# Layer 0 of an attention and feed-forward kernel: the second head pair's PV and output matmuls in the next iteration

### What does this kernel compute?

```python
q = (query @ wq).reshape(bs, s, 32, 128).transpose(0, 2, 1, 3)
k = (key @ wk).reshape(bs, s, 8, 128).transpose(0, 2, 1, 3)
v = (value @ wv).reshape(bs, s, 8, 128).transpose(0, 2, 1, 3)
q, k = _rope(q), _rope(k)          # x * cos + rotate_half(x) * sin
scores = einsum('bhgqd,bhkd->bhgqk', q.reshape(bs, 8, 4, s, 128), k) / sqrt(128)
w = softmax(where(mask, scores, -1e9))
out = einsum('bhgqk,bhkd->bhgqd', w, v)
out = out.transpose(...).reshape(bs, s, 32 * 128) @ wo
x = x + out                        # query is layernorm(x), key and value are ctx
```

### What was edited?

For layer 0 a new class lists the steps. The second pair's PV and outputs (`PV 1`, `O 1`) of an iteration stand in heads 0 and 1 of the next one, and after the last iteration in a block of their own ("end"). The first pair's outputs are split: four in head 2, four in head 3. Both value projections stand in head 0, and the value transposes in head 1. All scores, masks and exponentials of a head (`start`) stand ahead of its projections, and the low parts of the last head's transposes ahead of the next iteration's first exponentials. The first iteration is taken out of the hardware loop. The values go to two row buffers and two transpose banks instead of one of each; the weights O0 and O1 are loaded at other places in the list. VectorE still does both halves' D, A and H. Core of the diff:

```diff
+    def steps(self, j, kind):
+        if kind == "end":
+            return [] if j else ([("I", "O1", 0), ("L", 3, 0), ("L", 3, 1)] + [("PV", 1, n) for n in range(4)]
+                                 + [("O", 1, b) for b in range(B)])
...
+        start = s[0] + m[0] + s[1] + m[1] + low + e[0] + n[0] + e[1] + n[1]
+        q = tagged("Q", (j + 1) % 4)
+        d, a, h = ([[(x, unit[0], 0)] for unit in q] for x in "DAH")
+        end = t[0] + t[1]
+        if j == 0:
+            v = tagged("V", 0)
+            pv = [[] if opening else [("PV", 1, x)] for x in range(4)]
+            return (item["O1"] + start + q[0] + d[0] + pv[0] + pv[1] + q[1] + d[1] + a[0] + pv[2] + pv[3] + h[0]
+                    + a[1] + v[0] + h[1] + v[1] + item["QA"] + end)
+        if j == 1:
+            w = tagged("W", 0)
+            o = [[] if opening else [("O", 1, b)] for b in range(B)]
+            return (item["KV"] + start + q[0] + d[0] + w[0] + w[1] + q[1] + d[1] + a[0] + o[0] + o[1] + h[0]
+                    + a[1] + o[2] + o[3] + h[1] + o[4] + o[5] + o[6] + o[7] + end)
+        o = tagged("O", 0, B)
+        if j == 2:
+            pv = tagged("PV", 0, 4)
+            return (item["O0"] + start + q[0] + d[0] + pv[0] + pv[1] + q[1] + d[1] + a[0] + pv[2] + pv[3] + h[0]
+                    + a[1] + o[0] + h[1] + o[1] + o[2] + o[3] + end)
+        if closing:
+            return start + o[4] + o[5] + o[6] + o[7] + end
...
+        return (item["QB"] + start + k[0] + kd[0] + k[1] + kd[1] + ka[0] + kh[0] + ka[1] + kh[1]
+                + q[0] + d[0] + q[1] + d[1] + a[0] + o[4] + o[5] + h[0] + a[1] + o[6] + h[1] + o[7] + end)
...
-            scores = s[0] + m[0] + s[1] + m[1] + low
-            if j < 3:
-                before = (item["O0"], item["QA"], item["KV"])[j]
-                after = (v[:1], v[1:], pv[0])[j]
-                return (before + scores + e[0] + n[0] + q[:1] + d[:1] + w[max(j - 1, 0):j] + e[1] + n[1] + a[:1]
-                        + q[1:] + d[1:] + h[:1] + a[1:] + h[1:] + after + t)
-            return (item["QB"] + scores + o[0][:2] + e[0] + n[0] + o[0][2:3] + e[1] + n[1] + o[0][3:]
-                    + item["O1"] + t + k_next[:1] + d[:1] + k_next[1:] + d[1:2] + a[:1] + h[:1]
-                    + q_next[:1] + d[2:3] + pv[1][:2] + a[1:2] + h[1:2] + pv[1][2:] + a[2:3] + h[2:3]
-                    + q_next[1:] + d[3:] + o[1][:2] + a[3:] + h[3:] + o[1][2:])
```

More of the change, by code:

```diff
@@ L26, with tagged, __init__, kind @@
 ITEM = 1024
+def tagged(kind, j, n=2):
+    return [[(kind, j, u)] for u in range(n)]
+class Grouped:
+    def __init__(self, name, iters, ring_base, soft_base, item_base):
+        self.name, self.iters, self.heads, self.shared_kv, self.rope = name, iters, 4, True, True
+        self.v_cols, self.v_units = HD, 2
+        self.first = [("K", 0, 0), ("K", 0, 1), ("Q", 0, 0), ("Q", 0, 1)]
+        self.early = ["KV", "QA", "QB"]
+        self.items = ["QA", "KV", "O0", "QB", "O1"]
+        self.ring_base, self.soft_base, self.item_base = ring_base, soft_base, item_base
+        self.loop_ring, self.loop_item = ring_base + 4, item_base + len(self.early)
+        self.kinds = ("first", "mid", "last", "end")
+        self.times = {"first": 1, "mid": iters - 2, "last": 1, "end": 1}
+        self.tokens = {k: [t for j in range(self.heads) for t in self.steps(j, k)] for k in self.kinds}
+        self.ring_end = self.loop_ring + self.total(("K", "Q", "V", "PV", "O"))
+        self.soft_end = soft_base + 2 * self.heads * iters
+        self.item_end = self.loop_item + self.total(("I",))
+    def steps(self, j, kind):
+        if kind == "end":
+            return [] if j else ([("I", "O1", 0), ("L", 3, 0), ("L", 3, 1)] + [("PV", 1, n) for n in range(4)]
+                                 + [("O", 1, b) for b in range(B)])
+        opening, closing = kind == "first", kind == "last"
+        s, m, e, n, t = (tagged(x, j) for x in "SMENT")
+        low = [] if opening and j == 0 else [("L", (j - 1) % 4, u) for u in range(2)]
+        item = {x: [] if opening and x == "O1" or closing and x[0] != "O" else [("I", x, 0)]
+                for x in ("O0", "O1", "QA", "QB", "KV")}
+        start = s[0] + m[0] + s[1] + m[1] + low + e[0] + n[0] + e[1] + n[1]
[19 more added lines that the diff above has]
+            return start + o[4] + o[5] + o[6] + o[7] + end
+        k = tagged("K", 0)
+        kd, ka, kh = ([[(x, unit[0], 0)] for unit in k] for x in "DAH")
+        return (item["QB"] + start + k[0] + kd[0] + k[1] + kd[1] + ka[0] + kh[0] + ka[1] + kh[1]
+                + q[0] + d[0] + q[1] + d[1] + a[0] + o[4] + o[5] + h[0] + a[1] + o[6] + h[1] + o[7] + end)
+    def kind(self, i):
+        if not isinstance(i, int):
+            return "mid"
+        return {0: "first", self.iters - 1: "last", self.iters: "end"}[i]
+    def total(self, names, until=None):
+        kinds = self.kinds if until is None else self.kinds[:self.kinds.index(until)]
+        return sum(self.times[k] * len([t for t in self.tokens[k] if t[0] in names]) for k in kinds)
+    def count(self, i, names, token, start):
+        k = self.kind(i)
+        mine = [t for t in self.tokens[k] if t[0] in names]
+        at = start + self.total(names, k) + (0 if token is None else mine.index(token) + 1)
+        return at if isinstance(i, int) else i * len(mine) + at
+    def ring(self, i, unit):
+        return self.count(i, ("K", "Q", "V", "PV", "O"), unit, self.loop_ring)
+    def bank(self, unit):
+        mine = [t for t in self.tokens["mid"] if t[0] in ("K", "Q", "V", "PV", "O")]
+        return (self.loop_ring + self.total(("K", "Q", "V", "PV", "O"), "mid") + mine.index(unit)) % 4
+    def soft(self, i, j, u, back=0):
+        at = self.soft_base + 2 * j + u + 1 - 8 * back
+        return i * 8 + at if isinstance(i, int) else i * 8 + (at + 8)
+    def item(self, i, name):
+        return self.count(i, ("I",), name and ("I", name, 0), self.loop_item)
@@ L29, with __init__ @@
 class Layer:
[L37 to L40, removed]
+    def __init__(self, name, iters, heads, ring_base, soft_base, item_base, slots):
+        self.name, self.iters, self.heads, self.shared_kv = name, iters, heads, False
+        self.rope = False
+        self.v_cols = heads * HD
@@ L141 @@
 ITEMS = TAIL_ITEM + 1
-assert FFN_RING % 4 == 0 and L1.ring_base % 4 == 0 and len(L0.units) % 4 == 0 and len(L1.units) % 4 == 0
+L0_RING = len([t for t in L0.tokens["mid"] if t[0] in ("K", "Q", "V", "PV", "O")])
+assert FFN_RING % 4 == 0 and L1.ring_base % 4 == 0 and L0_RING % 4 == 0 and len(L1.units) % 4 == 0
+L0_SLOTS = [0, 1, 2, 0, 1]
 def slot_plan():
-    slot = [0, 1, 0] + L0.slots * (L0.iters - 1) + [2, 1]
+    slot = [0, 1, 0] + [2, 1, 0, 2] + L0_SLOTS * (L0.iters - 2) + [0, 2] + [1]
     slot += [0, 1] * (len(FFN_ITEMS) // 2)
@@ L162 @@
 assert len(SLOT) == ITEMS and all(SLOT[n] != SLOT[n - 1] for n in range(1, ITEMS))
-ROPE_ITER = len([n for n in L0.units if n[0] in "KQ"])
-ROPE_ALL = len([n for n in L0.units if n[0] in "KQ"]) * L0.iters
+ROPE_ITER = len([t for t in L0.tokens["mid"] if t[0] in "KQ"])
+ROPE_ALL = len(L0.first) + L0.total(("K", "Q"))
 def numbered(names):
@@ L377, in rope_count @@
         def rope_count(layer, i, unit):
-            order = [n for n in layer.units if n[0] in "KQ"]
             if i is None:
                 return layer.first.index(unit) + 1
-            return i * len(order) + (len(layer.first) + order.index(unit) + 1)
+            return layer.count(i, ("K", "Q"), unit, len(layer.first))
         def hi_count(layer, i, unit):
-            order = layer.high
             base = 0 if layer is L0 else HI_L1
@@ L389, in hi_count @@
                 return base + layer.first.index(unit) + 1
+            if layer is L0:
+                return layer.count(i, ("K", "Q", "PV"), unit, len(layer.first))
+            order = layer.high
             k = order.index(unit)
@@ L424, in freed_by @@
                 if name == "O1":
-                    return layer.ring(i, ("O", 0, B - 1))
-                return layer.ring(i, ("O", 1, B - 1), back=1) if not isinstance(i, int) else layer.ring(i - 1, ("O", 1, B - 1))
+                    return layer.ring(i, None)
+                return None if layer.kind(i) == "first" else layer.ring(i, ("O", 1, B - 1))
             if name == "QA":
@@ L438, in item_plan @@
                 return n, SLOT[n - 1], 16 * loads(n - 1)
+            if layer is L0:
+                k = [t[1] for t in layer.tokens["mid"] if t[0] == "I"].index(name)
+                at = layer.loop_item + layer.total(("I",), "mid") + k
+                return n, SLOT[at], i * (16 * L0_SLOTS.count(SLOT[at])) + 16 * loads(at)
             k = layer.items.index(name)
@@ L444, in loop @@
         def loop(eng, layer, body):
+            if layer is L0:
+                body(0, False)
+                with eng.Fori(0, layer.iters - 2) as i:
+                    body(i, False)
+                body(layer.iters - 1, True)
+                body(layer.iters, True)
```

(139 more changed lines are left out.)

81 lines of the change are left out of this document (20 added, 61 removed).

### Where does the old version spend its time?

How to read it: one execution, slowest core, us unless ns; L and a number is a source line. 1 busy time by engine, 2 the same in 40 slices (tenths; PEclk the granted TensorE clock), 3 DMA queues, 4 the chain that set the end, 5 groups by cost and what they waited for, 6 DMA issues and landing times.

```text
span 1798.5 us, 27104 instructions
## 1 busy us (share of the span) xinstructions
PE 1674.2 (93%) x9066; PEld 1434.9 (80%) x9066; DVE 1201.0 (67%) x2033; ACT 801.6 (45%) x2080; POOL 667.3 (37%) x443
## 2 busy tenths in 40 slices
PE   4898989898989899897899999999999999999977
PEld 3787878787878788676688888888888888888854
DVE  7676868676767776867565655566555565655567
ACT  4444444444444444332344544444544544544432
POOL 3334343434343433455323323423433433432323
PEclk9798989898989898999799999999999999999977
DMA  5100010101010100111011111111111111101001
GB/s 178 36 24 35 23 35 23 35 23 35 23 35 23 35 24 12 47 30 50 26 37 50 38 36 50 38 36 50 38 36 50 38 36 50 40 34 50 24 1 47
DMA packets 27133, 68.85 MB, mean 38 GB/s; under 512 B 4224, under 2 KB 9920, under 8 KB 27104
## 3 DMA queue, kind: packets, MB, share of 16 engines
q1 hardware_dynamic: 26816, 68.29, 11.2%
q10 hardware_dynamic: 288, 0.20, 0.0%
HBM read 66.37 MB, written 2.10 MB: 38 GB/s over the span
## 4 chain that ended last, share of the span: by engine, by line
PE 51%; DVE 2%; POOL 2%; ACT 1%; issue 0%; DVEq 0%
PE ring L820 20%; PE ring L835 10%; PE ring L847 10%; PE ring L919 2%; PE scores L877 2%; PE turned L900 2%; PE ring L1076 1%; PE ring L921 1%; PE scores L879 1%; PE ring L1098 0%; PE ring L1151 0%; POOL prod L1771 0%; POOL PVO L1776 0%; DVE prod L1237 0%; POOL xs L1751 0%
## 5 line engine op out<-in xcount | busy, mean ns | idle before, releaser
L1682 POOL TENSOR_TENSOR probs<-probs,rsum 128x512 f32<-128x512 f32 x128 | 144.3, 1130 | 629.4 <-DVE rsum L1353 453.4
L621 ACT ACTIVATE probs<-probs,nmax 128x128 f32<-128x128 f32 x512 | 199.1, 390 | 373.5 <-DVE nmax L1343 373.3
L847 PE MATMUL ring<-wO_hi,PVO 128*128 128x512 f32 x1024 | 324.8, 393 | 0.0
L1359 DVE TENSOR_TENSOR xs<-ring,xs 128x512 f32<-128x512 f32 x256 | 171.9, 685 | 87.3 <-PE ring L847 85.8
L847 PEld LDWEIGHTS ring<-wO_hi,PVO 128*128 128x128 f32 x1024 | 192.9, 188 | 44.2 <-DVE prod L1286 1.6
L847 PE MATMUL ring<-wO_lo,PVO 128*128 128x512 f32 x512 | 200.0, 391 | 0.0
L867 PE MATMUL scores<-KT,QT_hi 128*128 128x128 f32 x512 | 106.3, 309 | 54.0 <-DVE QT_lo L1308 54.0
L835 PE MATMUL ring<-wKV_hi,cT_hi 128*128 128x256 f32 x512 | 149.7, 292 | 0.0
L1677 POOL TENSOR_TENSOR rot<-rot,table 128x512 f32<-128x512 f32 x80 | 103.5, 1294 | 113.4 <-ACT rot L601 113.4
L835 PE MATMUL ring<-wKV_hi,cT_lo 128*128 128x256 f32 x512 | 145.5, 284 | 0.0
L835 PE MATMUL ring<-wKV_lo,cT_hi 128*128 128x256 f32 x512 | 145.3, 284 | 0.0
(11 more groups left out here) (264 smaller groups left out, 4409.1 us busy)
## 6 DMA issues: line engine op xcount, KB each, us to landing
raw<-in_stream SPq DMA_DIRECT2D x111, 512.0 KB, 3.3
xs<-in_x SPq DMA_DIRECT2D x2, 1024.0 KB, 9.6
table<-in_position_bias SPq DMA_DIRECT2D x32, 64.0 KB, 1.8
out<-xs SPq DMA_DIRECT2D x8, 256.0 KB, 2.1
rot<-in_ctx_t SPq DMA_DIRECT2D x1, 512.0 KB, 8.2
prod<-in_ctx_t SPq DMA_DIRECT2D x1, 512.0 KB, 9.0
neg<-in_ctx_t SPq DMA_DIRECT2D x1, 512.0 KB, 9.2
raw<-in_ctx_t SPq DMA_DIRECT2D x1, 512.0 KB, 10.0
```

The lines of the kernel that those rows point to most:

```text
L621: ins = act.activation(p, p, ACT.Exp, bias=nmax[:, u, t:t + 1], accum_out=ssum[:, u, t:t + 1])
L847: mm = pe.matmul(bank[:], OT[a][:, h, b * S:(b + 1) * S], W["O"][e][:, h * D:(h + 1) * D], start=(h == 0 and k == 0), stop=(h == 1 and k = ...
L1359: dve.tensor_tensor(xs[:, b, :], ring[ring_bank(layer, i, unit)][:], xs[:, b, :], ALU.add).then_inc(ring_freed, 1)
L1682: pool.tensor_tensor(p, p, rsum[:, u, :].rearrange("p (b a) -> p b a", a=1).to_broadcast([128, 4, S]), ALU.mult).then_inc(p_ready, 1)
```

### How fast was the old version?

| what | before |
|---|---|
| time, median of 3 runs (lowest to highest) | 1792.65 us (1792.55 to 1796.66) |
| span of the profiled execution | 1798.5 us |
| TensorE busy | 1674.2 us (93%) |
| VectorE busy | 1201.0 us (67%) |
| ScalarE busy | 801.6 us (45%) |
| GpSimd busy | 667.3 us (37%) |
| mean granted clock of TensorE | 0.946 |

### What was predicted before the run?

TensorE was taken to bound layer 0, with breaks. Waits of 6.0 us plus clock of 5.9 us, less about 1 us overlap, gave 11 us; eight times that less 10 us is some 80 us, so 1710 us, between 1688 and 1745.

### Did it help?

New time over old: 0.9506, so faster.

The changed kernel took 1705.25 us (median of 4 runs, 1701.7 to 1707.35) against 1792.6 us before (4 runs, 1792.28 to 1796.66). That is 87.4 us less. The ratio, taken from the means of the runs, is 0.9506, with a 95% interval of 0.949 to 0.9521. The profiled execution of the changed kernel took 1707.35 us, with a span of 1705.4 us.

The account below looks back on a forecast made before the run.

Parts of the forecast that it names:

- Waits of 6.0 us an iteration: Layer 0, seven of eight iterations: TensorE's 42 waits for rotated queries, 42.2 us in all, filled by the moved matmuls.
- A clock worth up to 5.9 us an iteration, with 1 us of overlap: Layer 0: TensorE's clock falls after waits, costing 5.9 us at most an iteration; about 1 us overlaps with idle time.
- The three stretches summed for the 5.9 us: One layer 0 iteration: three 5 us stretches after TensorE waits, at clocks 0.72, 0.60 and 0.50.
- The sum, 11 us an iteration less 10 us at the ends: Layer 0: eight times 11 us saved, less 10 us for the unfilled first iteration and small new bank ring waits.
- Filler longer than the longest wait of 2.3 us is enough: Behind layer 0's second query projections: fillers of 2.7, 10.9 and 5.4 us in heads 0, 1, 2 each exceed 2.3 us.
- The way to a slower kernel: later exponentials, and waits for ring banks instead: Layer 0: rotation copies 1.6 us later, TensorE waits for ring banks; adds 50 us, 1843 us; slower given 0.04.

### Why was the prediction right?

**The main cause.** In layer 0 TensorE no longer waits for the rotated queries, and its clock no longer falls after such waits. Over seven iterations the waits fell from 42.2 to 3.3 us, the granted clock of the stretch from 90 to 660 us rose from 0.93 to 1.00, and a steady iteration from 90.1 to 76.6 us. It is the PV and output matmuls behind the query projections that do it: put ahead of the projections in the same heads, the same matmuls gave 1997.35 us, and left at the end of their own iteration, with the rest of the change kept, 1806.45 us, against 1705.25 us.

**Waits of 6.0 us an iteration would be filled.** Right: 42 waits of 42.2 us became 7 of 3.3 us, and all of layer 0 went from 54.0 to 12.8 us. The 6.0 us are a mean: before, six iterations had 6.7 us each and the last, which has no next QA and KV weights to split, 2.1 us.

**A clock worth up to 5.9 us an iteration, with 1 us of overlap.** Right in the main, and shown by a run that leaves the waits as they are: the kernel before with unused matmuls in its waits kept a clock of 1.00 and took 85.0 us an iteration instead of 90.1, which is 5.1 us. The three stretches summed for the 5.9 us were not all that ran slow: those from 346 to 351 and 356 to 361 us of the same iteration read 0.93 and 0.89, another 0.9 us at most.

**The sum, 11 us an iteration less 10 us at the ends.** Both terms were too small, and the errors cancelled in part, so that a forecast within 5 us of the measured time is partly luck. (Eight times 11 less 10 is 78, which gives 1715 us; it was rounded to 80 and 1710.) An iteration gave 13.5 us; eight times that is 108 us, and 87.4 were measured, so the first and the last iterations gave about 21 us less. The first has nothing delayed to fill with: ahead of 100 us the waits for the rotated queries were 11.8 us before and are 9.4 us after, the longest 5.5 us. The last had little to win, only 2.1 us of them before. Of the 13.5 us, 5.1 are the clock and 6.6 the waits (the trace of one iteration before has 6.7 us of waits for the rotated queries and 0.4 for a bank, after 0.5); about 2 us are left. The list of waits may hide most of that, as the end of the last matmul ahead of a wait is modelled as busy: where it has 0.81 and 2.29 us, unused matmuls held TensorE for 1.04 and 2.52 us, 0.23 us more each, or by estimate 1.4 us in six waits. The profiled execution before was also longer than any timed run (a span of 1798.5 us against at most 1797.14 us), so the traces overstate the gain a little.

**Filler longer than the longest wait of 2.3 us is enough.** The conclusion held, but the reason behind the 2.3 us was missed. The last step of the rotation on VectorE (QT_lo), 0.69 us by itself, was stretched to 2.75 us by GpSimd's split of the next weights into high and low parts, and with two of the five weight splits of an iteration (QA and KV) left out, the kernel before took 1742.44 us, 50 us less. The change cures most of this as well: with longer work behind the projection the rotation comes ahead of the split (QT_lo at 405.19 us, the split of the weights QB at 407.61 us); under the split of QA a cast still takes 1.77 us instead of 0.43 us, but no wait follows. How much of the move of the second pair's matmuls works this way was measured without the move: 1806.45 us with all splits, 1761.64 us with three of the five left out, 1705.25 us with the move. By these runs 45 of its 101 us are the collision, and 56 us are hidden rotation with the clock that falls after its waits. With the move undone, the split of the first pair's outputs undone, or the filler put ahead of the projections, the forecast fell short each time (60, 40 and at most 145 us against 101, 70 and 292 us): the traces show the collision and a low clock (0.91, 0.93 and 0.82 from 90 to 660 us) in all three, and only in the first was the collision's share measured.

**The way to a slower kernel: later exponentials, and waits for ring banks instead.** It didn't come about. After, the waits between 100 and 760 us show none for a ring bank in layer 0; before there were seven of 0.4 us. What the order of the exponentials, the second value buffers or the new place of the value projections cost or give by themselves wasn't tried.

### What carries over to other kernels?

Where one engine waits for a chain on three others, look for work that depends on none of them and put it right behind the step that starts the chain; the same work ahead of that step didn't hide the chain here (1997 against 1705 us). Before sizing the filler, look at the durations in the chain one by one: an operation that takes four times its usual time may have met another engine, and keeping the two apart can be worth nearly as much as the filler (45 against 56 us here). A short wait of TensorE costs more than its length when the clock falls after it, so count both (6.7 us of waits and 5.1 us of clock an iteration here).

### What did the runs show of the hardware that wasn't expected?

A VectorE operation that reads two SBUF tensors (QT_lo, 0.69 us) took 2.71 to 2.83 us when it came 0.06 to 0.36 us after the start of a GpSimd operation of 2.3 to 2.5 us on SBUF tensors. It ended 0.55 us after GpSimd's operation, so most of its own work seems to have come behind it. With GpSimd's operation cut to one column (0.19 us) it took 0.69 us again. A VectorE cast from SBUF to SBUF, with one input, was stretched in the same way, from 0.43 to 2.45 us, and ended 0.28 us after GpSimd's operation. The Trainium skill has the reason on its page "SBUF — State Buffer", section "Who interferes with whom": VectorE and GpSimd share a pair of ports, held for a whole instruction, which a VectorE operation with two SBUF inputs or a cast in a two-port mode also wants. These runs agree with it for the form with two inputs; the cast met the same delay, but no run shows in which mode it ran. The profile shows the collision as a longer VectorE operation, and puts the wait of TensorE behind it down to VectorE.

TensorE's clock doesn't ask whether a result is used: matmuls whose results were overwritten kept it at 1.00 where it was 0.93 from 90 to 660 us, and made a kernel 31 us faster. Where it falls isn't told by the length of a wait alone. In the kernel before without two of its weight splits, two iterations that follow each other had waits of 0.80 and 0.23 us ahead of head 1's scores. In the first, from 382.01 to 462.73 us (80.7 us), the clock stayed at 1.00; in the second it read

```profile
475.00:480.00 5.00, 4.30 (x26) 4.03 (x27) 4.68 (x8) 2.15 (x7) 0.19 (x1) 0.81 0.33 105
480.00:485.00 5.00, 5.00 (x22) 4.04 (x21) 2.42 (x6) 2.43 (x8) 1.42 (x2) 0.84 0.00 0
```

around and right after the same two waits, which ended at 475.47 and 477.26 us.
